# Bias rows moved from TensorE matmuls to VectorE additions, and staged loads replaced by plain ones, in an eight-core attention block

### What does this kernel compute?

```python
q = x @ Wq.T + bq ; k = x @ Wk.T + bk ; v = x @ Wv.T + bv
sq, sk = elu(q) + 1, elu(k) + 1        # 16 query heads, 4 K/V heads, head size 128
kv    = einsum('bhsd,bhse->bhde', sk, v)
norm  = einsum('bhsd,bhd->bhs', sq, sk.sum(axis=2))
attn  = einsum('bhsd,bhde->bhse', sq, kv) / (norm[..., None] + 1e-6)
x = layernorm(x + attn @ Wo.T)
# base_out = x @ W_base.T + b_base; the router takes one of 8 experts, rank 16
x = layernorm(x + base_out + delta * 2.0)
```

### What does the change do?

The bias rows of K and V are spread over 128 partitions once, by two matmuls ahead of the first tile and two copies to SBUF in bf16; VectorE adds them for each tile (one more operation for K; for V the addition takes the place of the copy), and the pair of bias matmuls in each tile is gone. The K/V weights come as one transfer, and slabs 0 and 1 follow it through GpSimd's queue as all the others do. All of Wo comes through GpSimd's queue in eight chunks, two in flight; its staging and conversions are gone, and the loads of the first three x tiles no longer wait for them. The ksum row lies in another buffer.

```diff
--- before.py
+++ after.py
@@ -20,7 +20,7 @@
 NSLAB_OWN = 8
 ATT_EPS = 1e-6
 LN_EPS = 1e-5
-WO_CH = 5
+WO_CH = 8
 WB_CH = 8
 N_P2W = WO_CH + WB_CH
 
@@ -215,7 +215,7 @@
 
         xt_p2 = [sb("xt_p2a", [128, D], F32), sb("xt_p2b", [128, D], F32),
                  sb("xt_p2c", [128, D], F32)]
-        ksrow = fpA[0:1, :]
+        ksrow = xt_p2[0][0:1, :]
         sq_p2 = sb("sq_p2", [128, D], BF16)
         sq_p2b = sb("sq_p2b", [128, D], BF16)
         sqp = [sq_p2, sq_p2b]
@@ -256,11 +256,7 @@
         sXTe = sem("sXTe")
         sXTo = sem("sXTo")
         sWO = [sem("sWOa"), sem("sWOb")]
-        sWKV = [sem("sWKVa"), sem("sWKVb")]
-        sKVC = sem("sKVC")
-        sSG = [sem("sSGa"), sem("sSGb"), sem("sSGc"), sem("sSGd")]
-        sWOC = sem("sWOC")
-        sSTG = [sem("sSTGa"), sem("sSTGb"), sem("sSTGc")]
+        sPre = sem("sPre")
         sWB = sem("sWB")
         sStp = sem("sStp")
         sKVm = sem("sKVm")
@@ -287,46 +283,40 @@
         block = ctx.enter_context(nc.Block())
 
         def slab_wait(eng, g):
-            if g <= 1:
-                eng.wait_ge(sKVC, 2 * (g + 1))
-            else:
-                s = sXTe if g % 2 == 0 else sXTo
-                eng.wait_ge(s, 16 * (g // 2))
+            s = sXTe if g % 2 == 0 else sXTo
+            eng.wait_ge(s, 16 * (g // 2 + 1))
 
         @block.tensor
         def _(tensor):
             tensor.wait_ge(sStp, 1)
-            tensor.wait_ge(sWLa, 16)
-
+            tensor.wait_ge(sWLa, 32)
+
+            tensor.matmul(psK[0], onesr[:, :], rowkv[:, 0:512],
+                          start=True, stop=True, skip_group_check=True)
+            tensor.matmul(psV[0], onesr[:, :], rowkv[:, 512:1024],
+                          start=True, stop=True,
+                          skip_group_check=True).then_inc(sPre, 1)
             for t in range(NTC_ALL):
                 par = t % 2
                 s_idx = t // 2
                 toff = (t - 2 * s_idx) * 128
                 slab_wait(tensor, s_idx)
+                if t == 0:
+                    tensor.wait_ge(sPre, 3)
                 if t >= 2:
-                    tensor.wait_ge(sDVE1, 3 * (t - 1))
+                    tensor.wait_ge(sDVE1, 4 * (t - 1))
                 for dc in range(16):
-                    if t == 0 and dc % 4 == 0:
-                        i = dc // 4
-                        tensor.wait_ge(sWKV[i % 2], 16 * (i // 2 + 1))
-                    elif t == 1 and dc == 0:
-                        tensor.wait_ge(sWKV[0], 32)
-                        tensor.wait_ge(sWKV[1], 32)
                     lhs = slab[s_idx % 2][:, dc, toff:toff + 128]
                     tensor.matmul(psK[par], lhs, wkv_sb[:, dc, 0:512],
-                                  start=(dc == 0), stop=False,
+                                  start=(dc == 0), stop=(dc == 15),
                                   skip_group_check=True)
-                    tensor.matmul(psV[par], lhs, wkv_sb[:, dc, 512:1024],
-                                  start=(dc == 0), stop=False,
-                                  skip_group_check=True)
-                tensor.matmul(psK[par], onesr[:, :], rowkv[:, 0:512],
-                              start=False, stop=True, skip_group_check=True)
-                tensor.matmul(psV[par], onesr[:, :], rowkv[:, 512:1024],
-                              start=False, stop=True, skip_group_check=True
-                              ).then_inc(sKVm, 1)
+                    mm = tensor.matmul(psV[par], lhs, wkv_sb[:, dc, 512:1024],
+                                       start=(dc == 0), stop=(dc == 15),
+                                       skip_group_check=True)
+                mm.then_inc(sKVm, 1)
                 if t >= 1:
                     tp = t - 1
-                    tensor.wait_ge(sDVE1, 3 * t)
+                    tensor.wait_ge(sDVE1, 4 * t)
                     for h4 in range(4):
                         tensor.matmul(psKV[:, h4 * 128:(h4 + 1) * 128],
                                       sk_t[tp % 2][:, h4 * 128:(h4 + 1) * 128],
@@ -338,7 +328,7 @@
                                   start=(tp == 0), stop=(tp == NTC_ALL - 1),
                                   skip_group_check=True).then_inc(sAcc, 1)
             tp = NTC_ALL - 1
-            tensor.wait_ge(sDVE1, 3 * NTC_ALL)
+            tensor.wait_ge(sDVE1, 4 * NTC_ALL)
             for h4 in range(4):
                 tensor.matmul(psKV[:, h4 * 128:(h4 + 1) * 128],
                               sk_t[tp % 2][:, h4 * 128:(h4 + 1) * 128],
@@ -450,16 +440,12 @@
                         tensor.wait_ge(sDVE2, d2abs[(v - 1, "s")])
                     sq = sqp[v % 2]
                     for h in range(16):
-                        if v == 0:
-                            if h < 10 and h % 2 == 0:
-                                i = h // 2
-                                tensor.wait_ge(sWO[i % 2], 16 * (i // 2 + 1))
-                            elif h >= 10:
-                                tensor.wait_ge(sWOC, h - 9)
+                        if v == 0 and h % 2 == 0:
+                            i = h // 2
+                            tensor.wait_ge(sWO[i % 2], 16 * (i // 2 + 1))
                         elif v == 1 and h == 0:
-                            tensor.wait_ge(sWO[0], 48)
-                            tensor.wait_ge(sWO[1], 32)
-                            tensor.wait_ge(sWOC, 6)
+                            tensor.wait_ge(sWO[0], 16 * (WO_CH // 2))
+                            tensor.wait_ge(sWO[1], 16 * (WO_CH // 2))
                         for j in range(4):
                             mm = tensor.matmul(psA[:, j * 512:(j + 1) * 512],
                                                sq[:, h * 128:(h + 1) * 128],
@@ -519,12 +505,12 @@
             vector.memset(onesf[:, :], 1.0)
             vector.memset(onesb[:, :], 1.0)
             vector.memset(onesr[:, :], 1.0).then_inc(sStp, 1)
-            stage_srcs = [fpA, fpB, xt_p2[0], xt_p2[1]]
-            for k in range(4):
-                vector.wait_ge(sSG[k], 16)
-                vector.tensor_copy(slab[k // 2][:, 8 * (k % 2):8 * (k % 2) + 8, :],
-                                   stage_srcs[k][:, :].rearrange(
-                                       "p (c n) -> p c n", c=8)).then_inc(sKVC, 1)
+
+            bkbc = sqh[:, 0:512]
+            bvbc = sqh[:, 512:1024]
+            vector.wait_ge(sPre, 1)
+            vector.tensor_copy(bkbc, psK[0]).then_inc(sPre, 1)
+            vector.tensor_copy(bvbc, psV[0]).then_inc(sPre, 1)
 
             dcnt = [0]
 
@@ -537,15 +523,17 @@
             for t in range(NTC_ALL):
                 par = t % 2
                 vector.wait_ge(sKVm, t + 1)
+                t1k = scr1[:, 512:1024]
+                op(vector.tensor_tensor(t1k, psK[par], bkbc, ALU.add))
                 if t >= 1:
                     vector.wait_ge(sACT1, t)
-                op(vector.tensor_scalar(scr1[:, 0:512], psK[par], 0.0, None, ALU.min))
+                op(vector.tensor_scalar(scr1[:, 0:512], t1k, 0.0, None, ALU.min))
                 vector.wait_ge(sACT1, t + 1)
                 if t >= 2:
                     vector.wait_ge(sAcc, t - 1)
-                op(vector.scalar_tensor_tensor(sk_t[par][:, :], psK[par], 0.0,
+                op(vector.scalar_tensor_tensor(sk_t[par][:, :], t1k, 0.0,
                                                scr2[:, 0:512], ALU.max, ALU.add))
-                op(vector.tensor_copy(vb_t[par][:, :], psV[par]))
+                op(vector.tensor_tensor(vb_t[par][:, :], psV[par], bvbc, ALU.add))
 
             vector.wait_ge(sAcc, NTC_ALL)
             vector.tensor_copy(kvb[:, :], psKV).then_inc(sFin, 1)
@@ -620,10 +608,6 @@
                                          rn3[:, 8:16, :], ALU.mult))
             e1seg(NTC_OWN - 1)
             e2seg(NTC_OWN - 1, [0, 1, 2, 3])
-            for k, dc in enumerate([10, 11, 12, 13, 14, 15]):
-                vector.wait_ge(sSTG[k % 3], 16 * (k // 3 + 1))
-                vector.tensor_copy(U0[:, dc, :],
-                                   xt_p2[k % 3][:, :]).then_inc(sWOC, 1)
 
             dd = [0]
 
@@ -697,7 +681,7 @@
         def _(scalar):
             scalar.preload_act_table(AF.Exp)
             for t in range(NTC_ALL):
-                scalar.wait_ge(sDVE1, 3 * t + 1)
+                scalar.wait_ge(sDVE1, 4 * t + 2)
                 scalar.activation(scr2[:, 0:512], scr1[:, 0:512], AF.Exp).then_inc(sACT1, 1)
             for u in range(NTC_OWN):
                 for j in range(2):
@@ -708,8 +692,6 @@
             def x_load(v):
                 if v == 0:
                     scalar.wait_ge(sFin, 4)
-                if v < 3:
-                    scalar.wait_ge(sWOC, 4 + v)
                 scalar.dma_start(out=xt_p2[v % 3][:, :],
                                  in_=x_own[v * 128:(v + 1) * 128, :]).then_inc(
                                      sX3[v % 3], 16)
@@ -740,17 +722,10 @@
         @block.gpsimd
         def _(gpsimd):
```

(38 more changed lines are left out.)

### What does the profiler show before the change?

One profiled execution on the slowest core, in us unless ns is written; L12 is line 12 of the kernel. 1 busy time (PEld: TensorE's weight loads), 2 busy tenths in 40 slices (PEclk: granted clock), 3 DMA queues, 4 the chain that ended last, 5 costly groups with the idle time before them and its releaser, 6 DMA issues.

```text
span 1542.2 us, 17061 instructions; the slowest of 8 cores (1513.6 to 1542.2 us)
## 1 busy us (share of the span) xinstructions
PE 1351.1 (88%) x6676; PEld 601.5 (39%) x6808; DVE 681.1 (44%) x881; ACT 123.2 (8%) x210; POOL 66.2 (4%) x73
## 2 busy tenths in 40 slices
PE   1699999999999997988888883489999999999975
PEld 0243334444443443443443332144444444444432
DVE  0222222222222222588888887145455554555533
ACT  0000000000000000110110110000001000010000
POOL 1010000010000000000000000000000000000000
PEclk9899999999999997999999996789999999999987
DMA  9777876667776554044442207932222232222201
GB/s 170 150 70 75 96 95 83 82 85 95 90 86 65 61 67 55 7 76 83 82 82 55 56 28 144 248 99 82 69 69 69 96 110 69 69 69 96 82 28 55
DMA packets 103023, 129.11 MB, mean 84 GB/s; under 512 B 4512, under 2 KB 86432, under 8 KB 98080
## 3 DMA queue, kind: packets, MB, share of 16 engines
q0 software_dynamic: 88704, 67.19, 34.0%
q1 hardware_dynamic: 11936, 44.04, 8.7%
q10 hardware_dynamic: 2304, 16.78, 3.1%
HBM read 170.02 MB, written 25.17 MB: 127 GB/s over the span
## 4 chain that ended last, share of the span: by engine, by line
PE 62%; DVE 20%; DMA 12%; issue 3%; ACT 1%; DVEq 1%; POOL 0%; SPq 0%; ACTq 0%; POOLq 0%
PE psB L498 14%; PE psA L464 14%; PE psA L316 12%; PE psA L319 12%; DMA u<-xt_full 6%; DMA u<-wkv_t 3%; DVE norm L612 2%; DMA xt_p2c<-wo_t 2%; DVE sq_p L586 1%; DVE sq_p2b L586 1%; PE psB L503 1%; DVE fpB L611 1%; DVE sqh L617 1%; DVE sqhT L577 1%; DVE sqh L619 1%
## 5 line engine op out<-in xcount | busy, mean ns | idle before, releaser
L316 PE MATMUL psA<-u 128*128 128x512 bf16 x993 | 383.4, 386 | 45.9 <-DVE u L525 32.2
L319 PE MATMUL psA<-u 128*128 128x512 bf16 x1008 | 388.9, 386 | 20.7 <-DVE u L546 10.3
L498 PE MATMUL psB<-u,sqhT 128*128 128x512 bf16 x1004 | 232.8, 382 | 1.9 <-issue 1.0
L542 DVE TENSOR_SCALAR u<-psA 128x512 f32<-128x512 f32 x64 | 44.3, 692 | 344.6 <-PE psA L324 344.6
L316 PEld LDWEIGHTS psA<-u 128*128 128x128 bf16 x1024 | 101.5, 99 | 195.3 <-issue 85.2
L464 PE MATMUL psA<-u,sq_p 128*128 128x512 bf16 x497 | 123.9, 395 | 32.3 <-DVE u L625 16.2
L319 PEld LDWEIGHTS psA<-u 128*128 128x128 bf16 x1024 | 101.6, 99 | 116.8 <-issue 7.0
L498 PEld LDWEIGHTS psB<-u,sqhT 128*128 128x128 bf16 x1024 | 100.4, 99 | 115.4 <-issue 4.3
L464 PE MATMUL psA<-u,sq_p2b 128*128 128x512 bf16 x499 | 119.1, 385 | 3.9 <-DVE fpA L643 2.9
L400 PE MATMUL psA<-u 128*128 128x512 bf16 x496 | 113.6, 382 | 6.9 <-DVE ksum_bc L559 3.0
L400 PE MATMUL psB<-u 128*128 128x512 bf16 x497 | 112.6, 379 | 3.9 <-DVE sq_p2b L586 2.3
(11 more groups left out here) (118 smaller groups left out, 941.6 us busy)
## 6 DMA issues: line engine op xcount, KB each, us to landing
u<-xt_full POOLq DMA_DIRECT2D x30, 1024.0 KB, 16.0
y<-fpB SPq DMA_DIRECT2D x16, 1024.0 KB, 6.3
u<-wq_t POOLq DMA_DIRECT2D x8, 1024.0 KB, 21.9
u<-xt_own POOLq DMA_DIRECT2D x8, 1024.0 KB, 9.8
u<-wbase_t POOLq DMA_DIRECT2D x8, 1024.0 KB, 18.3
xt_p2a<-x_own ACTq DMA_DIRECT2D x6, 1024.0 KB, 4.9
u<-wo_t POOLq DMA_DIRECT2D x5, 1024.0 KB, 14.5
xt_p2b<-x_own ACTq DMA_DIRECT2D x5, 1024.0 KB, 4.8
```

Of the source, the lines that this page charges most:

```text
L316: tensor.matmul(psK[par], lhs, wkv_sb[:, dc, 0:512], start=(dc == 0), stop=False, skip_group_check=True)
L319: tensor.matmul(psV[par], lhs, wkv_sb[:, dc, 512:1024], start=(dc == 0), stop=False, skip_group_check=True)
L498: tensor.matmul(psB[:, j * 512:(j + 1) * 512], sqhT[:, dc * 128:(dc + 1) * 128], wbase_sb[:, dc, j * 512:(j + 1) * 512], start=(dc == 0), ...
L542: op(vector.tensor_scalar(scr1[:, 0:512], psK[par], 0.0, None, ALU.min))
```

### What were the times without the change?

| what | value |
|---|---|
| time, median of 2 runs | 1547.77 us |
| profiled execution, its own time | 1543.71 us |
| its span, slowest core (4) | 1542.2 us |
| spans of the eight cores | 1513.6 to 1542.2 us |
| TensorE busy | 1351.1 us, 88% |
| VectorE busy | 681.1 us, 44% |
| TensorE in 0 to 40 us / 40 to 60 us | busy 5.74 / 9.86 us |
| TensorE in 400 to 600 us | busy 193.04 us of 200, DMA share 0.56 |
| TensorE waits in 75 to 600 us, as recorded | 10.3 us put to VectorE L546, 9.3 us to slab loads |
| VectorE idle ahead of L542 in the K/V stage | 344.6 us over 63 tiles |
| TensorE in 985 to 1000 us | busy 2.20 us, granted clock 0.52, DMA share 1.01 |

### What did the forecast say?

The prediction took TensorE to bound the kernel where the change acts. Its terms, 23 us gained in the K/V stage, 3 lost at the start and 5 at the turn, gave -15 us: 1533 us, range 1512 to 1554.

### Did it help?

The edit saved 1.0% of the run time.

The changed kernel takes 1535.2 us (median of 11 runs) against 1548.3 us of the kernel before, run beside it (median of 10): a ratio of 0.990, interval 0.987 to 0.993, about 15 us gained. The runs of the changed kernel spread over 1524 to 1542 us, those of the kernel before over 1544 to 1554. The profiled execution of the changed kernel (1542.3 us, span 1540.7 us on core 6) is at the upper end, so its stages are compared over all eight cores.

What follows compares the result with a forecast made beforehand.

Steps and rivals of the forecast that it cites:

- TensorE bounds the K/V stage, VectorE's work is free: K/V stage: TensorE sets the 8.19 us tile; VectorE's added work fits its idle time of some 5 us a tile.
- The bias pair is worth 34.6 us: K/V stage: removing two bias matmuls, 0.54 us a tile, from all 64 tiles takes out 34.6 us.
- Slab loads take back a third, some 12 us: K/V stage: slab loads not hidden behind shorter tiles lose an estimated third of the bias gain, leaving 23 us.
- a slab load just fits behind two tiles: K/V stage: a 16.0 us slab load just fits behind two tiles shrinking from 16.4 to 15.3 us.
- those queued behind a Wq load do not: K/V stage: slab loads queued behind a Wq load do not fit behind their two tiles.
- The 16.0 us that I used: Slab loads, in K/V stage and at the start: landing time taken for one 1 MB slab.
- The start loses 3 us: Start: weights in one transfer, first slab behind it, ready at about 52 us with a whole tile left; 3 us lost.
- the 30 us that were forecast at the least: Start: four weight chunks without the staging traffic beside them should take some 30 to 35 us.
- The turn loses 5 us: Turn to the second phase: eight Wo chunks and three x tiles end at about 1003 us, not 998.2; 5 us lost.
- the forecast's 1003: Turn: time for the last Wo chunk, 991 us plus what the three x tiles take from the chunks.
- The way to the other side: K/V stage: slab loads already bound it, bias time was spare; twice the start and turn losses, about 1564 us; no separate chance.

### Why was the prediction right, and where its terms were off?

The main cause of the measured gain: the bias matmuls of 64 K/V tiles left TensorE, and with that part of the change alone the kernel took 0.985 of the time before, 23.5 us less. The whole change measured 0.990, about 15 us less; the median was 1535.2 us, where 1533 was predicted. The outcome and the mechanism of the K/V stage are the predicted ones; that the number came out within some 2 us is luck, as three of its terms were off and their errors nearly cancel.

**TensorE bounds the K/V stage, VectorE's work is free: right.** With half of each slab left out, so that loads never hold it up, the changed kernel keeps TensorE 100% busy from 80 to 530 us, with the additional pass over K and the two additions in place.

**The bias pair is worth 34.6 us: too small.** I took the distance from the last projection matmul to the second bias matmul, 0.54 us. What the removal ends is the distance to the matmul behind the pair, 0.85 us, less the 0.21 us that are left now: 0.64, and 41 us for 64 tiles. With half of each slab left out in both kernels the stage behind the first tile went from 519.4 to 479.2 us, 40.2 us for 63 tiles.

**Slab loads take back a third, some 12 us: right in kind, too small.** Of 41 us, 23.5 arrived with the bias part alone, so some 17 were taken back (11 to 24 by the interval). With half of each slab left out, the kernel before gained 11.5 us (ratio 0.9925) and the changed kernel 25 us (0.974 against 0.990), so the shorter tiles added some 14 us of waiting, 11 either way; the medians of the stage say 16. The two errors nearly cancel: 34.6 less a third was 23, 41 less 17 is 24.

I said that a slab load just fits behind two tiles and that those queued behind a Wq load do not. The first half holds in the main: with no other load beside the slabs most pairs of the changed kernel last 15.09 us without a wait, and such slabs landed in a median of 13.1 us over the eight cores. The 16.0 us that I used is a median over slabs with and without company. The second half has the wrong slab: the late one is issued just ahead of the other load, not behind it. Those slabs landed in a median of 16.4 us, and 24.7 of the 28.7 us that the pairs lost per core fall on them.

**The start loses 3 us: the delay was sized too small.** The weights took the 30 us that were forecast at the least (29.8, and the bias rows behind them 31.0). The slab behind them took 22.9 us on the slowest core and not 16; on the eight cores it took 12.8 to 24.5, always with the second slab issued 1.2 us behind it, and why it varies so stays open. The first tile was done 9 us later by the median of the cores, 66.2 against 57.1 us, and 7.5 us later by their mean. With the changed start alone the kernel lost 4.8 us (2 to 7), while its first tile came 6 to 7 us later by the mean of the cores and their mean span grew by 5.7 us.

In the kernel before, weights and slabs arrive side by side: in its first 75 us GpSimd's queue has 42.6% of the engines' time and SyncE's 40.8%. In the changed kernel the bias rows landed only after the weights that were issued ahead of them in the same queue. The Trainium skill, page "DMA: Bandwidth & Descriptors", section "Queues, rings and completion order", says that a DMA engine takes turns between queue rows packet by packet; the nearly equal shares of the two queues agree.

**The turn loses 5 us: right.** With all of Wo in GpSimd's queue alone the kernel lost 5.2 us (2 to 8), and the turn of the whole change is 3.6 us longer by the median of the cores. On the slowest core the last chunk landed at 996.7 us, 46.2 us after the end of the Q stage; before it was 43.6 us, and the forecast's 1003 would be 48.4. How much of it the x tiles take wasn't separated.

**The way to the other side, that slab loads bound the stage and the bias time was spare: wrong, but a part of it was true.** With half of each slab left out the kernel before took 11.5 us less (7 to 16), so slabs already held it up by some 12 us.

### What carries over to other kernels?

A matmul pair's price is read from its neighbours: from the start of the matmul ahead of it to the start of the one behind, before and after, not from its own two starts. Before shortening a loop, compare its length with the landing time of the load that hides behind it, and take that time from the loads that have company: here 15.1 us of work covered a slab alone (13.1 us) and not one with another load issued right behind it (16.4 us), and 14 to 17 of 41 us were lost. Leaving half the bytes out is a cheap way to see how much. Here, putting loads of two queues into one cost time in both places, 4.8 and 5.2 us. A delay that differs between cores is better given with its mean beside its median.

### What did the runs show of the hardware?

A slab of 1024 KB landed in a median of 16.2 us in the changed kernel, half of it in 6.2 us. Part of the difference beyond the bytes is company in the queue: over the eight cores, slabs with no other load right behind or ahead of them landed in 13.1 us, and half slabs of that kind in 5.9 us. With another load issued right behind them it was 16.4 and 10.7 us.

VectorE's minimum took 0.69 us with its source in PSUM (512 float32 a partition) and 0.43 us with it in SBUF, so the additional pass over K, itself 0.69 us, costs VectorE some 0.43 us more a tile. The Trainium skill, page "VectorE: DVE Perf Modes", section "Why PSUM operands drop a tier", gives the reason that a faster mode needs both SBUF read ports, and the trace agrees in direction.

The same instruction took 0.94 us at a place where GpSimd was issuing a slab load. VectorE and GpSimd in the timeline of the changed kernel, core 6:

```profile
478.23 1.14 POOL L750 DMA_DIRECT2D u<-xt_full  x1 [13.95 <-PE psA L313]
478.66 0.94 DVE L530 TENSOR_SCALAR u<-u 128x512 f32<-128x512 f32 x1 [0.17 <-DVE u L527]
...
486.20 0.43 DVE L530 TENSOR_SCALAR u<-u 128x512 f32<-128x512 f32 x1 [0.17 <-DVE u L527]
```

The one at 478.66 begins inside GpSimd's issue (478.23 to 479.37) and ends at 479.60, 0.23 us after it; the one at 486.20 meets none. On all eight cores, no minimum that began outside such an issue took more than 0.43 us, while those that began more than 0.25 us into one all took 0.93 to 1.10 us; those that began in its first 0.2 us took 0.43. The Trainium skill, page "SBUF — State Buffer", section "SBUF: two separate sides", says that the two engines share a port pair which one of them holds for a whole instruction. The trace agrees that one waits for the other, but not for the whole issue: held back until 479.37, the minimum would have ended at 479.80. It costs this kernel nothing, as VectorE waits for TensorE in each tile.
